# Second layer's corrections in a two-layer LoRA kernel: one wide product per tile, the halves added on VectorE, the rounds spread over the product order

**Profile.** The page is one execution under the profiler, slowest core; times in us unless marked ns, Lnnn a source line. Parts: engine busy times, 40 slices in busy tenths (PEclk is TensorE's granted clock), DMA queues, the critical chain, the costliest instruction groups (busy, mean ns, idle before and its releaser), DMA issues.

```text
span 72.6 us, 1132 instructions
## 1 busy us (share of the span) xinstructions
PE 68.8 (95%) x407; PEld 60.4 (83%) x407; DVE 50.3 (69%) x124; ACT 32.0 (44%) x57; POOL 11.3 (16%) x15
## 2 busy tenths in 40 slices
PE   5989999999999999999999999999999999999950
PEld 2259899999999999999888888898887888888930
DVE  0071669569999999999999845949992240299630
ACT  5164586489989992694554035110513500000000
POOL 4000000000000000000000039960007990000000
PEclk9999999999999999999999999999999999999999
DMA  0899999970000000000000000000000000039952
GB/s 9 292 277 384 396 409 425 433 279 16 0 0 0 0 5 0 0 0 0 0 0 0 0 9 0 0 5 0 0 0 9 0 0 0 0 132 380 379 192 72
DMA packets 3173, 7.45 MB, mean 103 GB/s; under 512 B 608, under 2 KB 992, under 8 KB 2912
## 3 DMA queue, kind: packets, MB, share of 16 engines
q1 hardware_dynamic: 3168, 7.38, 27.1%
HBM read 5.28 MB, written 2.10 MB: 102 GB/s over the span
## 4 chain that ended last, share of the span: by engine, by line
PE 90%; DMA 4%; ACT 1%; DVE 1%; issue 0%; DVEq 0%
PE ps L481 25%; PE ps L483 25%; PE ps L482 25%; PE ps L596 5%; DMA s<-in_s 4%; PE ps L600 4%; PE ps L599 4%; PE ps L569 2%; ACT s_h L249 1%; DVE xt L403 1%; DVEq L402 0%
## 5 line engine op out<-in xcount | busy, mean ns | idle before, releaser
L189 POOL TENSOR_TENSOR xt<-xt,s 128x512 f32<-128x512 f32 x8 | 10.5, 1344 | 48.1 <-DVE gated L388 48.1
L318 DVE TENSOR_TENSOR s_l<-s,s_h 128x1024 fp32r<-128x1024 f32 (+5 forms) x11 | 10.0, 934 | 3.2 <-ACT s_h L249 3.1
L245 ACT COPY s<-ps 128x512 f32<-128x512 f32 x8 | 4.7, 587 | 12.8 <-PE ps L483 12.8
L403 DVE SCALAR_TENSOR_TENSOR xt<-ps,bias,xt 128x512 f32<-128x512 f32 (+1 forms) x9 | 5.8, 691 | 5.7 <-PE ps L483 5.7
L481 PE MATMUL ps<-cw_h,xt_h 128*128 128x272 f32 x32 | 9.3, 290 | 0.0
L482 PE MATMUL ps<-cw_l,xt_h 128*128 128x272 f32 x32 | 9.2, 288 | 0.0
L483 PE MATMUL ps<-cw_h,xt_l 128*128 128x272 f32 x32 | 9.2, 287 | 0.0
L249 ACT CAST s_h<-s 128x256 fp32r<-128x256 f32 (+4 forms) x7 | 4.6, 669 | 4.2 <-DMA s<-in_s 4.1
L482 PEld LDWEIGHTS ps<-cw_l,xt_h 128*128 128x128 f32 x32 | 6.0, 189 | 0.0
L483 PEld LDWEIGHTS ps<-cw_h,xt_l 128*128 128x128 f32 x32 | 6.0, 188 | 0.0
L481 PEld LDWEIGHTS ps<-cw_h,xt_h 128*128 128x128 f32 x32 | 6.0, 188 | 0.0
(11 more groups left out here) (120 smaller groups left out, 168.5 us busy)
## 6 DMA issues: line engine op xcount, KB each, us to landing
xt<-in_xt SPq DMA_DIRECT2D x2, 1024.0 KB, 9.8
out<-xt SPq DMA_DIRECT2D x7, 256.0 KB, 2.1
s<-in_s SPq DMA_DIRECT2D x2, 516.0 KB, 6.3
m2b<-in_m2b SPq DMA_DIRECT2D x1, 512.0 KB, 7.4
s<-in_s SPq DMA_DIRECT2D x1, 324.0 KB, 4.6
m<-in_m SPq DMA_DIRECT2D x1, 272.0 KB, 7.7
s<-in_s SPq DMA_DIRECT2D x1, 260.0 KB, 2.8
s<-in_s SPq DMA_DIRECT2D x1, 256.0 KB, 3.0
```

The costliest lines, as they stand in the source:

```text
L189: nc.gpsimd.tensor_tensor(result[:, h, j, :], result[:, h, j, :], terms[:, n, :], ALU.add).then_inc(x_plus, 1)
L245: nc.scalar.copy(terms[:, n, :], ps[:, bank, :]).then_inc(term_out, 1)
L318: return nc.vector.tensor_tensor(out, whole, hi.bitcast(f32), ALU.subtract)
L403: nc.vector.scalar_tensor_tensor(result[:, h, j, a:b], ps[:, bank, a:b], bias[:, j:j + 1], result[:, h, j, a:b], ALU.add, ALU.add).then_in ...
```

**Timings so far.**

- time, median of 3: 74.47 us (74.09 to 74.89)
- the profiled execution: 74.38 us, span 72.6 us
- TensorE busy: 68.8 us, 95% of the span
- granted TensorE clock: 0.999

**Reference program.**

```python
def layer(x, W, Wr, A, B, bias):               # layer 1: bias = 0; layer 2: LANG = 0
    logits = x @ Wr.T + LANG * one_hot(ids)
    gates  = softmax over the two largest logits, 0 elsewhere
    h      = einsum("td,erd->ter", x, A)
    return x @ W.T + bias + 2 * einsum("ter,te,eor->to", h, gates, B)
out = x + layer2(layer1(x))
```

**Patch.** Each token tile's correction is two products where it was three. The high rows meet the high and the low columns in one product of 272 columns, and the low rows meet the high columns in one of 136. VectorE adds the two halves of 136 columns, in two additions in a chain. A tile takes a bank of its own, so the eight tiles run in three rounds over banks 2, 3 and 4, each round waiting for the additions of the one before. The rounds stand between `p1(1)`, `lora1(0)`, `lora1(1)`, `lora1(2)` and `lora1(3)`, and `transposes(1, 0)` now stands ahead of `p7(1)`. The subtraction that makes `b2_l` moves into the first round's additions. ScalarE's program isn't touched.

```diff
--- before.py
+++ after.py
@@ -46,7 +46,8 @@
 BANK_C22, BANK_C12, BANK_C11, BANK_C21 = (5, 1), (6, 2), (7, 3), (0, 4)
 BANK_T = (3, 4, 4, 3)
 
-CORRECTIONS = [(2, 0, 3), (3, 3, 6), (4, 6, 8)]
+BANK_CORR = 2
+CORRECTIONS = [(0, 3), (3, 6), (6, 8)]
 BANK_LAST = 5
 Q = HT // 2
 
@@ -99,7 +100,8 @@
         xt_h, xt_l = sb("xt_h", [P, HALVES, KC, HT], f32r), sb("xt_l", [P, HALVES, KC, HT], f32r)
 
 
-        cw_h, cw_l = sb("cw_h", [P, NS, C0 + JW], f32r), sb("cw_l", [P, NS, C0 + JW], f32r)
+        cw = sb("cw", [P, 2, NS, C0 + JW], f32r)
+        cw_h, cw_l = cw[:, 0], cw[:, 1]
 
         zb_h, zb_l = sb("zb_h", [P, 3, JW], f32r), sb("zb_l", [P, 3, JW], f32r)
         m12 = sb("m12", [P, 2, JW], f32)
@@ -352,10 +354,15 @@
                                                         ALU.mult, ALU.add))
                     rows, scores = small[:, :, 0:ER], logit
                 else:
-                    for n, (bank, a, b) in enumerate(CORRECTIONS):
+                    for n, (a, b) in enumerate(CORRECTIONS):
                         dve.wait_ge(corr_done, n + 1)
-                        add(second[:, a:b, :], ps[:, bank, 0:(b - a) * SM].rearrange("p (t c) -> p t c", c=SM),
-                            small[:, a:b, SM:2 * SM]).then_inc(corr_added, 1)
+                        banks = ps[:, BANK_CORR:BANK_CORR + b - a, 0:2 * SM]
+                        then(add(second[:, a:b, :], banks[:, :, 0:SM], small[:, a:b, SM:2 * SM]))
+                        add(second[:, a:b, :], banks[:, :, SM:2 * SM], second[:, a:b, :]).then_inc(corr_added, 1)
+                        if n == 0:
+                            dve.wait_ge(in_b2, 16)
+                            dve.wait_ge(b2_hi, 1)
+                            lo(b2_l[:], b2[:], b2_h[:]).then_inc(b2_lo, 1)
                     dve.wait_ge(corr_added, len(CORRECTIONS))
                     rows, scores = second[:, :, 0:ER], second[:, :, ER:SM]
                 for i in range(NB):
@@ -464,9 +471,6 @@
             gates(0)
             lo_gated(0, 0)
             lo_gated(0, 1)
-            dve.wait_ge(in_b2, 16)
-            dve.wait_ge(b2_hi, 1)
-            lo(b2_l[:], b2[:], b2_h[:]).then_inc(b2_lo, 1)
             gates(1)
             lo_gated(1, 0)
             lo_gated(1, 1)
@@ -571,12 +575,15 @@
                 last.then_inc(tr_done, 1)
 
             def corrections(n):
-                bank, a, b = CORRECTIONS[n]
+
+                a, b = CORRECTIONS[n]
                 for i in range(a, b):
                     h, c = i // TILES, (i % TILES) * P
-                    last = product(ps[:, bank, (i - a) * SM:(i - a + 1) * SM],
-                                   [t[0][:, h, c:c + P] for t in (gt_h, gt_l)],
-                                   [t[:, KC, SM:2 * SM] for t in (cw_h, cw_l)], True, True)
+                    bank = BANK_CORR + i - a
+                    nc.tensor.matmul(ps[:, bank, 0:2 * SM].rearrange("p (s c) -> p s c", s=2), gt_h[0][:, h, c:c + P],
+                                     cw[:, :, KC, SM:2 * SM], start=True, stop=False, skip_group_check=True)
+                    last = nc.tensor.matmul(ps[:, bank, 0:SM], gt_l[0][:, h, c:c + P], cw_h[:, KC, SM:2 * SM],
+                                            start=False, stop=True, skip_group_check=True)
                 last.then_inc(corr_done, 1)
 
 
@@ -639,22 +646,26 @@
             p4(0, BANK_C21[0])
 
 
+            pe.wait_ge(g_lo, 2)
+            corrections(0)
             p1(1)
-            pe.wait_ge(g_lo, 2)
-            for n in range(len(CORRECTIONS)):
-                corrections(n)
             pe.wait_ge(corr_added, 1)
+            corrections(1)
+            lora1(0)
+            lora1(1)
+            pe.wait_ge(corr_added, 2)
+            corrections(2)
+            lora1(2)
+            lora1(3)
+            pe.wait_ge(corr_added, 3)
             p5(1)
             p6(1)
             p3(1)
+            transposes(1, 0)
             p7(1)
-            lora1(0)
-            lora1(1)
-            pe.wait_ge(corr_added, 3)
-            transposes(1, 0)
             transposes(1, 1)
-            for n in (2, 3, 4, 6):
-                lora1(n)
+            lora1(4)
+            lora1(6)
             pe.wait_ge(g_lo, 4)
             p2(1)
             lora1(5)
```

**Predicted.** The prediction took TensorE to bound the kernel from 45 us on. Its terms, -0.7 + 0.4 + 0.3 + 1.0 = +1.0 us on 74.47, gave 75.45 us, with a range of 74.6 to 76.2.

**Outcome.** New time over old: 1.0217, so slower.

| | before | after |
|---|---|---|
| time, median | 74.53 us (74.09 to 74.89) | 76.03 us (75.37 to 76.44) |
| the profiled execution | 74.38 us, span 72.6 us | 75.77 us, span 74.0 us |
| TensorE busy, share of the span | 95% | 93% |
| granted TensorE clock | 0.999 | 0.996 |

The ratio is 1.0217, with a 95% interval of 1.0175 to 1.0259: slower, by 1.5 us. The medians are of six runs each, and the kernel before is 0.06 us slower in them than in its first three.

The account below looks back on a forecast made before the run.

Parts of the forecast that it names:

- TensorE bounds this stretch: From 45 us on TensorE issues without a gap, so its issue time and any wait the new order gives count.
- The wide products save 0.7 us: Corrections: 24 products of 136 columns take 2.63 us; 8 of 272 and 8 of 136 take 1.9, saving 0.7.
- The first wait, 0.4 us: Ahead of corrections(0): free at 45.29, it needs both halves' low rows, ready at 45.65; about 0.4 us idle.
- The pairs of additions hold up the second and third rounds, 0.3 us: Rounds reuse banks 2 to 4; chained additions of 0.58 us each end after TensorE's products, together 0.3 us.
- The gates end later but ahead of their transposes: Layer two's gates end later, but still ahead of their transposes, so no wait was counted there.
- The low gated rows of layer two are ready 2.8 us after `p7(1)` ends: Copy, casts and subtractions follow p7(1); four transposes, lora1(4) and lora1(6) cannot cover them, leaving 1.0 us idle.

Follow-up runs that it names:

- all waits covered: Kernel after with p7(1) ahead of both transposes, the first wait split by halves, and lora2(0), lora2(1) ahead of p2(1): 73.95 us, ratio 0.9957.

**Why it is slower, and what of the prediction held.**

**The main cause.** The new order costs the time, through TensorE's waits for gated rows. The wide products make TensorE's own work 0.77 us shorter, and the new order adds 1.66 us of waits, 1.61 of them for gated rows, and 0.42 us that these waits cost beyond their length. The largest wait, 0.94 us ahead of `p2(1)`, comes from the order: `p7(1)` moved behind the first four transposes while ScalarE still copies `p7(1)`'s result before it casts the gated rows, and two groups of three products, `lora1(2)` and `lora1(3)`, that used to help cover this chain were spent earlier, behind the last correction round. They are worth more there: with `p7(1)` first, moving them back made the stretch 0.62 us longer, as a wait of 1.17 us opened behind the third round for one of 0.50 that closed. With `p7(1)` put back first the kernel took 74.98 us, and the stretch from the first product of `p4(0)` to the last of all lost 0.90 us of the 1.47 it had gained; with ScalarE's first cast moved ahead of the copy, and nothing else, 75.00 us and 0.73 us. In both, 0.10 us belongs to the longer tail of one execution (see below). With three narrow products in the new order the kernel took 76.25 us, so the wide products aren't what costs. With all waits covered it took 73.95 us beside 74.33 of the kernel before (ratio 0.9957, 0.9917 to 0.9996): they are a small gain.

The stretch adds up like this, by the starts in the two traces:

| term | predicted, us | measured, us |
|---|---|---|
| products of the corrections, at their distance inside a round | -0.7 | -0.77 |
| first wide product of each round, 0.23 instead of 0.13 us to the next | 0 | +0.31 |
| wait for both halves' low rows ahead of the first round | +0.4 | +0.41 |
| waits for the additions between rounds | +0.3 | +0.05 |
| wait for the gates ahead of the first transposes | 0 | +0.26 |
| wait ahead of `p2(1)` | +1.0 | +0.94 |
| first product after that wait, 0.34 instead of 0.23 us to the next | 0 | +0.11 |
| transposes split in two groups | 0 | +0.06 |
| longer tail of the profiled execution, cause open | 0 | +0.10 |
| sum | +1.0 | +1.47, of 1.47 |

The first two rows are -0.46 together. From 45.23 to 52.09 it is 6.85 us after, less 0.46 of waits 6.40. The same products took 6.86 before: 4.02 from 45.29 to 49.32, twelve of 0.232 for the four `lora1` groups, and 0.06 because the first full-width product behind the corrections stands 0.29 from the next. The split is worked out from the distances: eight tiles of 0.24 are 1.92, beside 2.69 for the narrow block with its edge, and three starts of rounds cost 0.10 each. The longer tail is the last fifty products, from the second of `p2(1)` on: 9.49 us in the profiled execution of the kernel after, 9.39 before, and 9.38 to 9.40 in five changed kernels.

**TensorE bounds this stretch, so issue time and waits alone count.** Right, but a wait costs more than its length: taking out waits of 0.70, 0.60 and 0.41 us (`p7(1)` put back, the cast moved, the first wait split) made the stretch 0.80, 0.63 and 0.49 us shorter, the longer tail left out. With all waits covered it was 1.89 us shorter, 1.79 without the tail.

**The wide products save 0.7 us.** Right for the products, 0.77, but 0.31 of it is given back, which the prediction had at nothing. A tile was counted as 0.13 + 0.11 us, and inside a round it does take 0.24 (45.94 to 46.18 in the profile). The first tile of each round takes 0.29 to 0.30. The reason is that the weight load of its first product stood behind the semaphore too and could not run ahead: it started at 47.87, with its product at 47.88. Where nothing held the first round (its wait split by halves) that product stood 0.13 from the next and not 0.23. With narrow products the first one of a round stood 0.17 from the next behind the wait, and 0.06 in the two rounds whose additions were done early, as in the kernel before; there the weights were loaded 0.24 us ahead of the product. So a wait of 0.02 us costs 0.1 us more. The edge behind a block of corrections costs 0.05 us in both kernels, and the short first product ahead of it gives that back, so three rounds cost no more than one by their edges. With narrow products in the same order the stretch was 0.40 us longer (0.50 without the longer tail), and with no waits left it was 0.43 us shorter than in the kernel before.

**The first wait, 0.4 us for low rows of which the first round needs only half.** Right, 0.41. With the wait split by halves the stretch fell by 0.59 us: this wait, 0.10 in the first tile (0.19 instead of 0.29), and the longer tail, less 0.03 for the tile that now waits for the second half.

**The pairs of additions hold up the second and third rounds, 0.3 us.** Too pessimistic, 0.05 of idle time (what the held weight loads cost is counted above). The first pair ended at 47.82 and not at 47.95, the second, behind the subtraction for `b2` (0.69 us), at 50.05 and not at 50.25, and TensorE was free at 47.85 and 50.09. A margin of a few hundredths could not be told ahead from estimates that are good to a tenth.

**The gates end later but ahead of their transposes.** Wrong, and the step that failed most in kind: 0.26 us idle. The prediction gives no numbers for it. In the middle of the gates VectorE needs an exponential from ScalarE, and that stands behind the copy of `p5(1)`'s term. Before, the copy ran at 51.02 and the exponential at 51.50, ahead of need at 52.31. After, the copy starts at 53.73, the exponential at 54.21, and VectorE waits 0.46 us for it. Without this the first gated rows would have been ready near 56.05 and not 56.51, ahead of TensorE, which was free at 56.25. With narrow products `p5(1)` came 0.5 us later in the stretch, and VectorE waited 0.93 us. No run moved the exponential, so this cause is read from the traces and not tested by itself.

**The low gated rows of layer two are ready 2.8 us after `p7(1)` ends, and TensorE, with too few products left, idles 1.0 us ahead of `p2(1)`.** Right in mechanism and size: from `p7(1)`'s end at 58.40 the low rows were ready 2.73 us later, and TensorE idled 0.94 us. "TensorE: Matmul & The Clock Gate" of the Trainium skill, in "Architectural detail: the array is 16× 32×32, not 1× 128×128", says that ScalarE and VectorE are strictly first in, first out. The trace agrees: the cast whose input was ready at 57 ran at 59.14, behind the copy at 58.66, and with the two exchanged in the program it ran at 57.58.

**The total.** 75.45 us was forecast (74.47 and 1.0 are 75.47), 76.03 measured, inside the range of 74.6 to 76.2 but near its upper end. The stretch grew by 1.47 us and not by 1.0. What the sum lacked is 0.31 for the held starts of the rounds, 0.26 for the exponential, 0.17 for the first product behind the last wait and the split transposes, and 0.10 for the tail; what it had too large is 0.25 for the rounds and 0.06 ahead of `p2(1)`, and the products saved 0.07 more. So the direction and the largest term rest on the right mechanism, and the nearness of the total owes something to errors that offset each other.

**What to carry to other kernels.**

When an order changes, follow each wait through the queues of every engine and not only through data: ask what stands ahead of the cast or the exponential on ScalarE, and when that becomes ready in the new order. Products that hide a wait can be spent only once; here two groups covered 1.17 us behind the third round and left 0.50 us open ahead of `p2(1)`, even with `p7(1)` back in its place. And a wait that asks for both halves where half the work needs one is worth splitting: it gave 0.5 us. Where a product waits for a semaphore its weight load waits too, so a semaphore that comes just in time still costs 0.1 us here.

**What the runs showed of the hardware.**

After a wait the first product of 512 columns stands 0.34 us from the next (61.18 to 61.52), and after transposes 0.31 to 0.32 (56.93 to 57.24), where 0.23 is usual, at a granted clock of 1.00 in all of it. So a wait costs its length and a tenth of a microsecond more. The tenth is paid even where the wait itself is 0.02 us: the first wide product of the second and third rounds stood 0.23 us from the next, and 0.13 in a round that nothing held.

Products of 136 columns follow each other in 0.11 us, nearly the 0.125 us of 272 columns, and transposes of 128 columns also in 0.11. The Trainium skill, "TensorE: Matmul & The Clock Gate", section "LDWEIGHTS (loading the stationary operand)", gives P / 1.2 ns for P columns of weights; by that formula 128 columns are an estimate of 107 ns. The trace agrees in the distance: each product here has weights of its own, and the narrow ones and their weight loads stand 110 ns apart, though the record of a single load is 0.19 us long and overlaps the next.

The subtraction of 128x512 with all operands in SBUF took 1.67 us in the kernel before:

```profile
45.57 1.67 DVE L318 TENSOR_TENSOR b_l<-b,b_h 128x512 fp32r<-128x512 f32 x1
```

And 0.69 us after:

```profile
47.74 0.69 DVE L320 TENSOR_TENSOR b_l<-b,b_h 128x512 fp32r<-128x512 f32 x1
```

Before, GpSimd was adding the whole time; after, it was done at 47.87. With the first wait split the subtraction ran from 47.13 and took 1.17 us, and GpSimd ended at 47.76. GpSimd's four additions took 5.47 us before and 5.01 after. The Trainium skill, "SBUF — State Buffer", section "SBUF: two separate sides", says that VectorE with two SBUF inputs and GpSimd reading SBUF share one pair of ports, which one of them holds for a whole instruction. The trace agrees, in four kernels: the subtraction ended 0.55 us behind the end of the GpSimd addition during which it had started (46.69 before, 47.87 after, 47.76 with the first wait split, 48.14 with narrow products in the new order). And in the kernel before the GpSimd addition that came next took 1.74 us where the others took 1.27 to 1.31.
